# Token names carried inside the sorted rows of a mixture-of-experts decoder layer, and the first rows loaded ahead of the second weights

### Which function is being tuned?

```python
x = layernorm(x + attn(x, w_qkv, w_out, gate))
x = layernorm(x + xattn(x, ctx, ctx, mask, Wq, bq, Wk, bk, Wv, bv, Wo, bo))
g = softmax(x @ Wr)                                  # 8 experts
top2_w, top2_idx = top_k(g, 2);  top2_w /= sum(top2_w)
hid = relu(einsum('bsh,ehf->bsef', x, W1))           # W1 (8, 256, 1024)
expert_out = einsum('bsef,efh->bseh', hid, W2)       # W2 (8, 1024, 256)
moe = sum(take(expert_out, top2_idx) * top2_w)
out = layernorm(x + moe)
```

### What was edited?

Each row of `sorted_x` becomes 272 words long: 256 of x2 and then the token's name as a float. In the attention block GpSimd copies the rows and the names into a wider buffer (`named`) before it scatters them; the scatters to `home_of_row`, its clearing and the 24 loads from it are gone, and GpSimd reads the name from the loaded row with four small operations a tile (`take_homes`). A row that belongs to no token carries a name past the tokens. At the start of the expert block the rows of tile 1 are now loaded ahead of the first weights of tile 1 and the second weights of tile 0. The table of half-filled tiles is worked out by VectorE at the end of the attention block. The unread matmuls at the end of the attention block go from 150 to 90, and 40 are issued at the start of the expert block.

```diff
-FILL_END = 150
-FILL_START = 0
+FILL_END = 90
+FILL_START = 40
...
-        self.xin = sb("xin", [P, 2, TILE // P, D], F32)
+        self.xin = sb("xin", [P, 2, TILE // P, ROW], F32)          # ROW = 272
...
-            if has(i, -3):
-                if i == 3:
-                    pool.wait_ge(names_cleared, 16)
-                for k in range(TOP):
-                    for t in range(TT):
-                        pool.indirect_dma_start(R.name_d, bass.IndirectOffsetOnAxis(ap=slot[:, k, t:t + 1], axis=0),
-                                                R.homes[:, k, (i - 3) * TT + t:(i - 3) * TT + t + 1], None)\
-                            .then_inc(R.named, 16)
...
             if has(i, -2):
+                tokens = slice((i - 2) * TT, (i - 1) * TT)
+                wait(pool, C.ln_done, i - 1)
+                wait(pool, scattered, 16 * TOP * TT * (i - 2))
+                pool.tensor_copy(named[:, :, :, D], R.homes[:, :, tokens])
+                for k in range(TOP):
+                    last = pool.tensor_copy(named[:, k, :, 0:D], x2[:, tokens])
+                last.then_inc(carried, 1)
 
                 wait(pool, slot_ready, i - 1)
+                wait(pool, carried, i - 1)
...
-                        pool.indirect_dma_start(R.xs_d, bass.IndirectOffsetOnAxis(ap=slot[:, k, t:t + 1], axis=0),
-                                                x2[:, (i - 2) * TT + t], None).then_inc(scattered, 16)
+                        pool.indirect_dma_start(R.xs_d,
+                                                bass.IndirectOffsetOnAxis(ap=slot[:, k, t:t + 1], axis=0),
+                                                named[:, k, t], None).then_inc(scattered, 16)
...
         route(B - 1, 5)
+        # the 21 VectorE operations of single_tiles() stand here now, at the end of the attention block
...
         def load_x(j, u):
             wait(sp, t_done, j - 1)
+            wait(sp, home_read, j - 1)
...
         sp.wait_ge(R.scattered, 16 * TOP * TT * B)
         load_x(0, 0)
+        load_x(1, 1)
         load_w1(1)
-        load_x(1, 1)
         load_w2(0)
 
         def step(j, u, i):
-            if j == 0:
-                sp.wait_ge(lone_ready, 1)
             if j + 2 < NTILE:
                 load_w1(j + 2)
             if j + 1 < NTILE:
                 load_w2(j + 1)
             if j + 2 < NTILE:
                 load_x(j + 2, u)
-            if j == 0:
-                sp.wait_ge(R.named, 16 * TOP * TT * B)
-            load_home(j, u)
...
-        for k in range(TOP):
-            for t in range(TT):
-                pool.indirect_dma_start(R.name_d, bass.IndirectOffsetOnAxis(ap=R.slot[:, k, t:t + 1], axis=0),
-                                        R.homes[:, k, (B - 1) * TT + t:(B - 1) * TT + t + 1], None)\
-                    .then_inc(R.named, 16)
+        def take_homes(j):
+            wait(pool, home_read, j)
+            pool.wait_ge(x_in[j % 2], 16 * (j // 2 + 1))
+            name, mine = xin[:, j % 2, 0:blocks(j), D], apart[:, j, 0:blocks(j)]
+            c.link(pool.tensor_scalar(away[:, 0:blocks(j)], name, float(TOP * B * S), None, ALU.is_ge))
+            c.link(pool.tensor_tensor(away[:, 0:blocks(j)], away[:, 0:blocks(j)], mine, ALU.mult))
+            c.link(pool.tensor_tensor(away[:, 0:blocks(j)], name, away[:, 0:blocks(j)], ALU.add))
+            pool.tensor_copy(home[:, j, 0:blocks(j)], away[:, 0:blocks(j)]).then_inc(home_read, 1)
+
+        for j in range(2):
+            take_homes(j)
 
         def step(j, u, i):
+            if j + 2 < NTILE:
+                take_homes(j + 2)
             pool.wait_ge(y_evac, j + 1)
-            pool.wait_ge(home_in[u], 16 * (j // 2 + 1))
+            pool.wait_ge(home_read, j + 1)
...
-        pe.wait_ge(tables_ready, 1)
+        nothing = R.zeros[:].bitcast(BF16)
         for _ in range(FILL_START):
-            pe.matmul(ph[:, 3, 0:P], identf[:], identf[:], start=True, stop=True)
+            pe.matmul(ph[:, 3, 0:P], nothing[:, 0:P], nothing[:, 0:P], start=True, stop=True)
+
+        pe.wait_ge(tables_ready, 1)
...
         last.then_inc(w1_low, 1)
-        single_tiles()
         evac_x(0, 0)
```

More of the change, by code:

```diff
@@ L27 @@
 TILE = 256
+ROW = 272
 BLOCKS = B * S * TOP // P + E - 1
@@ L120, in sb @@
             return ctx.enter_context(nc.sbuf_tensor(n, shape, dt))
-        self.homes = sb("homes", [P, TOP, NT], I32)
+        self.homes_i = sb("homes_i", [P, TOP, NT], I32)
+        self.homes = sb("homes", [P, TOP, NT], F32)
+        self.nowhere = sb("nowhere", [P, 1], I32)
+        self.single_f = sb("single_f", [P, 2, SINGLES], F32)
         self.slot = sb("slot", [P, TOP, TT], I32)
@@ L128, in __init__ @@
         self.run = sb("run", [P, E], F32)
-        self.zeros = sb("zeros", [P, D], F32)
+        self.zeros = sb("zeros", [P, ROW], F32)
         self.unscale = sb("unscale", [P, E, 2], F32)
@@ L146, in __init__ @@
         self.scattered = sem("scattered")
-        self.named = sem("named")
         self.slot_ready = sem("slot_ready")
@@ L161, in __init__ @@
         self.room = sb("room", [P, E], F32)
-        self.home_d = nc.dram_tensor("home_y", (TOP * B * S + E * ROOM + TILE, D), F32, kind="Internal").ap()
-        self.name_d = nc.dram_tensor("home_of_row", (E * ROOM + TILE, 1), I32, kind="Internal").ap()
-        self.xs_d = nc.dram_tensor("sorted_x", (E * ROOM + TILE, D), F32, kind="Internal").ap()
+        self.home_d = nc.dram_tensor("home_y", (TOP * B * S + NTILE * TILE, D), F32, kind="Internal").ap()
+        self.xs_d = nc.dram_tensor("sorted_x", (E * ROOM + TILE, ROW), F32, kind="Internal").ap()
 class Stream:
@@ L222, in __init__ @@
         self.wo = sb("wo", [P, KT, D], F32)
-        self.src = R.xin[:, cross]
+        self.src = R.xin[:, cross, :, 0:D]
         self.xT = sb("xT", [P, KT, S], F32)
@@ L316, in attention @@
     source_f = R.source_f
+    key_owner = sb("key_owner", [P, 2 * E], F32)
+    key_source = sb("key_source", [P, 2 * E], F32)
+    key = sb("key", [P, 2 * E], F32)
     rows_i = sb("rows_i", [P, B * S // TILE], I32)
@@ L319, in attention @@
     stage = R.raw1[:, 0]
+    named = R.raw1[:, 1, 0:TOP * TT * ROW].rearrange("p (k t d) -> p k t d", k=TOP, t=TT)
     raw = R.raw1[:, 1].rearrange("p (m k n) -> p m k n", m=4, k=KT)
@@ L339, in attention @@
     slot = R.slot
-    unnamed = sb("unnamed", [P, (E * ROOM + TILE) // P], I32)
     wr = sb("wr", [P, KT, E], F32)
@@ L380, in attention @@
     largest_all_ready = sem("largest_all_ready")
-    scale_chain = sem("scale_chain")
     logits_read = sem("logits_read")
@@ L387, in attention @@
     rest_ready = sem("rest_ready")
-    room_cleared = sem("room_cleared")
+    cleared = sem("cleared")
+    carried = sem("carried")
     owner_ready = sem("owner_ready")
     slot_ready = R.slot_ready
-    names_cleared = sem("names_cleared")
     scattered = R.scattered
@@ L469, in iteration @@
         def iteration(i, odd):
-            if i == 1:
-                sp.dma_start(R.name_d.rearrange("(p n) o -> p (n o)", p=P), unnamed[:]).then_inc(names_cleared, 16)
             if i == B:
                 sp.dma_start(R.xs_d[E * ROOM:E * ROOM + TILE].rearrange("(n p) d -> p n d", p=P),
-                             zeros[:].unsqueeze(1).to_broadcast((P, TILE // P, D))).then_inc(mask_written, 16)
+                             zeros[:].unsqueeze(1).to_broadcast((P, TILE // P, ROW))).then_inc(mask_written, 16)
             if has(i, -1):
@@ L508, in iteration @@
                     sp.dma_start(R.xs_d[bass.ds(row, P + S)].rearrange("(n p) d -> p n d", p=P),
-                                 R.zeros[:].unsqueeze(1).to_broadcast((P, (P + S) // P, D))).then_inc(room_cleared, 16)
+                                 R.zeros[:].unsqueeze(1).to_broadcast((P, (P + S) // P, ROW))).then_inc(cleared, 16)
         schedule(iteration)
@@ L549, in _ @@
         setup.link(pool.tensor_copy(R.tile_no[:], tile_no_i[:]))
-        setup.link(pool.iota(R.homes[:], pattern=[[B * S, TOP], [P, NT]], base=0, channel_multiplier=1))
-        setup.link(pool.iota(unnamed[:], pattern=[[1, (E * ROOM + TILE) // P]], base=TOP * B * S,
-                             channel_multiplier=(E * ROOM + TILE) // P))
+        setup.link(pool.iota(R.homes_i[:], pattern=[[B * S, TOP], [P, NT]], base=0, channel_multiplier=1))
+        setup.link(pool.tensor_copy(R.homes[:], R.homes_i[:]))
+        setup.link(pool.iota(R.nowhere[:], pattern=[[1, 1]], base=TOP * B * S, channel_multiplier=1))
+        setup.link(pool.tensor_copy(zeros[:, D:D + 1], R.nowhere[:]))
         setup.link(pool.iota(expert_no_i[:], pattern=[[1, E]], base=0, channel_multiplier=0))
@@ L618, in iteration @@
             if has(i, -2):
+                tokens = slice((i - 2) * TT, (i - 1) * TT)
[5 more added lines that the diff above has]
+                last.then_inc(carried, 1)
                 wait(pool, slot_ready, i - 1)
+                wait(pool, carried, i - 1)
                 if i - 2 == B - 1:
-                    pool.wait_ge(room_cleared, 16 * E)
```

(87 more changed lines are left out.)

### What did one profiled run look like?

The page is one execution under the profiler, slowest core; times in us unless marked ns, Lnnn a source line. Parts: engine busy times, 40 slices in busy tenths (PEclk is TensorE's granted clock), DMA queues, the critical chain, the costliest instruction groups (busy, mean ns, idle before and its releaser), DMA issues. The chain is left out here.

```text
span 851.6 us, 16729 instructions
## 1 busy us (share of the span) xinstructions
PE 674.1 (79%) x6344; PEld 531.6 (62%) x6344; DVE 594.5 (70%) x1261; ACT 363.1 (43%) x624; POOL 194.1 (23%) x224
## 2 busy tenths in 40 slices
PE   4259689888888987988897877653799999999940
PEld 3136467666666765766665544352599989999930
DVE  3563666686686775875866626344899988999866
ACT  1004134444345344443443451401566665576614
POOL 2312022115223241261160230312011211211210
PEclk9578889999999999999999998866799999999975
DMA  4755875565777749747655150627978888987562
GB/s 136 87 110 138 119 114 101 109 79 125 131 125 87 126 96 143 91 109 126 77 113 107 40 75 2 135 55 188 270 250 280 297 275 272 297 284 252 184 222 99
DMA packets 105078, 126.07 MB, mean 148 GB/s; under 512 B 13864, under 2 KB 94408, under 8 KB 105000
## 3 DMA queue, kind: packets, MB, share of 16 engines
q1 hardware_dynamic: 89208, 98.12, 53.6%
q10 hardware_dynamic: 11360, 17.57, 7.0%
q0 software_dynamic: 4432, 9.33, 3.0%
HBM read 84.51 MB, written 14.91 MB: 117 GB/s over the span
## 5 line engine op out<-in xcount | busy, mean ns | idle before, releaser
L957 ACT ACTIVATE p<-ps 128x384 f32<-128x384 f32 (+1 forms) x256 | 131.8, 543 | 97.6 <-PE ps L718 50.2
L1112 DVE TENSOR_REDUCE cross_mx<-pm 128x2 f32<-128x512 f32 x128 | 84.3, 686 | 56.6 <-PE pm L682 56.5
L1623 PE MATMUL ph<-xTt,w 128*128 128x256 f16 (+1 forms) x1152 | 111.0, 258 | 0.0
L1635 PE MATMUL py<-w,hid 128*128 128x256 f16 x936 | 105.9, 273 | 0.0
L1623 PEld LDWEIGHTS ph<-xTt,w 128*128 128x128 f16 x1152 | 97.7, 100 | 10.3
L1635 PEld LDWEIGHTS py<-w,hid 128*128 128x128 f16 x936 | 91.2, 98 | 10.4
L1115 DVE TENSOR_REDUCE self_mx<-pm 128x3 f32<-128x384 f32 x128 | 68.3, 553 | 32.8 <-PE pm L687 31.5
L1673 ACT ACTIVATE hid<-ph 128x512 f16<-128x512 f32 (+1 forms) x96 | 49.6, 517 | 82.4 <-PE ph L1623 82.4
L1592 POOL DMA_INDIRECT home_y<-yt,home x39 | 37.4, 958 | 191.5 <-DVE yt L1817 187.0
L686 PE MATMUL pm<-self_ks,self_qs 96*128 96x128 bf16 (+1 forms) x256 | 50.8, 255 | 28.1 <-DMA self_ks<-self_kp 16.5
L625 POOL DMA_INDIRECT sorted_x<-x,slot x32 | 31.5, 985 | 134.0 <-DVE slot L1261 126.7
(11 more groups left out here) (297 smaller groups left out, 1212.2 us busy)
## 6 DMA issues: line engine op xcount, KB each, us to landing
raw<-w SPq DMA_DIRECT2D x48, 1024.0 KB, 6.2
raw<-w ACTq DMA_DIRECT2D x16, 1024.0 KB, 7.2
self_qs<-self_qp SPq DMA_DIRECT2D x48, 128.0 KB, 4.7
cross_ks<-cross_kp SPq DMA_DIRECT2D x48, 128.0 KB
cross_qs<-cross_qp SPq DMA_DIRECT2D x48, 128.0 KB, 4.6
self_ks<-self_kp SPq DMA_DIRECT2D x42, 128.0 KB, 7.7
yg<-home_y SPq DMA_DIRECT2D x8, 512.0 KB, 7.7
xin<-sorted_x SPq DMA_DIRECT2D x15, 256.0 KB, 6.4
```

What stands on the lines that cost most here:

```text
L957: act.activation(p[:, h % (2 * FOUR), 0:n], ps[:, h % 2, 0:n], ACT.Exp).then_inc(exp_done, 1)
L1112: last = dve.tensor_reduce(T.mx[:, :, h], bank.rearrange("p (t k) -> p t k", t=TT), X, ALU.max)
L1623: last = pe.matmul(o, w1[:, u, a, k, f * P:(f + 1) * P], xT[:, u, b, k, 0:n_rows], start=(n == k == 0), stop=(n == len(PRODUCTS) - 1 and k ...
L1635: last = pe.matmul(py[:, u, t * D:(t + 1) * D], hid[:, u, a, f, t * P:(t + 1) * P], w2[:, j % 3, b, f], start=(f == n == 0), stop=(f == FT ...
```

### How long did it take before?

| | before |
|---|---|
| median of 3 runs | 854.0 us (852.33 to 854.87) |
| profiled execution, its own time | 853.34 us |
| span in the trace | 851.6 us |
| mean granted TensorE clock | 0.914 |
| busy: TensorE matmul / VectorE / ScalarE / GpSimd | 79% / 70% / 43% / 23% |
| DMA over the span | 126.07 MB, mean 148 GB/s |
| packets under 512 B | 13864 |

### What did the forecast say?

From 640 us TensorE (10.00 of 10 us busy) and VectorE (9.83) were taken as full, so gain meant starting that part earlier. +2 at the meeting and -6 after it gave about -4: 850.0 us, range 846.0 to 854.0.

### Faster or slower?

New time over old: 0.985, so faster.

The changed kernel takes 839.6 us (median of 4 runs, 837.6 to 846.4) against 853.9 us of the kernel before, run beside it: ratio 0.985, 95% interval 0.981 to 0.989.

A forecast was written before the change was run, and what follows sets the result against it.

The forecast's parts named there:

- the sum: Whole kernel: +2 us where the blocks meet and -6 after it, about -4 in all.
- In the attention block I count zero: Attention block: GpSimd loses 28 small scatters, gains two row copies a batch, but mostly waits for others; 0 us.
- +2 where the blocks meet: Between the blocks: VectorE, given the table of about 4.4 us, ends at about 581.1; experts open about 2 us later.
- -6 after the meeting: Start of the experts: first tile begins and tile 2's rows come 5 to 6 us earlier relative to the block's start.
- One-word packets crowd it: Wait for tile 2's rows, 5.20 us: bandwidth, DMA share 1.04 at only 231 GB/s; the one-word packets go.
- Removing small transfers in the steady part buys nothing: Experts from 640 us: TensorE busy 10.00 of 10 us, VectorE 9.83, so removing small transfers there gains nothing.
- The rival of a full 4.4 us at the meeting and a lower clock: Meeting costs 4.4 us, first tiles run at lower clock, loads stay bandwidth-bound: 857 us; chance of slower 0.08.

### Why was the prediction wrong, and where it was right?

The forecast was 850.0 us, the measured time 839.6 (from 853.9). The direction was right; the size was off by a factor of 3.6.

**The main cause was not in the sum.** In the traces 8.35 of the 16.1 us come from the start of the program, before anything that the sum looked at; the timed runs put this part at 6 to 8 of the measured 14.3 us (0.7% between the changed kernel and the one made to end with the second set of routines, 0.95% for the iota). In the kernel before, GpSimd's first affine select started 8.87 us late, waiting for nothing that the profile names, and TensorE's first matmul, at 10.29 us, waited for it; after the change these were 0.49 and 1.91 us. The reason lies in the execution before: the all-reduce over partitions leaves a second set of GpSimd routines in place, and new GpSimd code in the expert block (an iota for a table of places, ahead of the reading of the names) brings the first set back, so that the next execution finds it. Adding a single unread iota at that place to the kernel before removed the wait and gave 844.4 us beside 851.2 without it (ratio 0.9905, 0.9877 to 0.9933); adding an unread all-reduce at the end of the changed kernel brought a wait of 8.66 us back and gave 847.0 us (ratio 0.992 instead of 0.985). The Trainium skill, "GPSIMD Engine Reference", section "Instruction dispatch", says that the first call to a freshly loaded kernel pays a load of about 6 us with no profile instruction for it. The traces agree in kind, and in size for the all-reduce in the attention block (5.8 us). For the first set they show more, 7.8 us in the expert block of the changed kernel and 8.6 us at the start of the kernel before, and 9.4 us for an all-reduce added behind the last scatters of results. That the set outlives the execution is what these runs add.

**"In the attention block I count zero."** This is the step that failed: the block's start came 8.35 us earlier. The step weighed only what GpSimd loses (28 small scatters) and gains (two row copies a batch) there. Nothing speaks against it for that part: from the first maximum to the last scatter the traces differ by 1.6 us, less than kernels with nearly the same instructions differ among themselves (below). What it missed was that the block's length also hangs on the state in which the execution before leaves GpSimd.

**"+2 where the blocks meet."** Wrong: -0.4. The step took TensorE's unread matmuls to end last before the change, and VectorE, with the table moved to it, after the change. VectorE did end later, at 571.17 us, but neither engine was the last. The line of the last scatter of rows in the kernel before:

```profile
574.79 0.96 POOL L625 DMA_INDIRECT sorted_x<-x,slot  x1 [0.30 <-issue]
```

The expert block opened 8.4 us after the start of this scatter before the change and 8.0 after it, while it opened 4.0 us after the end of the unread matmuls before (579.18 to 583.20) and 5.7 after (567.16 to 572.88), and 6.5 us after VectorE's last operation before and 1.7 after. In the kernel before with only the loads' order and the table moved it was 8.8 us after the scatter. The records of the traces name what came last: GpSimd ends the block with a DRAIN, which ended at 582.95 us before the change and at 572.63 after it, and all engines went on within 0.3 us. The last packet of the scatters had landed at 580.00 and 570.77 us. In all eight traces the block opens 0.25 us after the end of this DRAIN, and the DRAIN ends 1.8 to 1.9 us after the last packet has landed in the five kernels whose rows carry the names, and 3.0 us after it in the three with names apart. So GpSimd's DRAIN, with the landing of the rows ahead of it, set the time, and the two engines' tails had time to spare.

**"-6 after the meeting."** Right in size: tile 1's first product came 19.35 us after the opening instead of 25.21, and the last product 6.5 us earlier. The reasons given were the order of the loads, the table moved away, and the transfers of names. TensorE waits for the rows of tile 2 ahead of tile 1's product. Their load was issued 11.4 us after the opening before the change (594.56) and 11.7 after it (584.57), so nothing made it start earlier; it landed after 13.3 us before and 7.1 after, and that is the whole gain. Moving the loads' order and the table alone in the kernel before left tile 1 at 26.0 us (ratio 0.998, 0.995 to 1.001), and putting the order back in the changed kernel left its time at 839.4 us; the table alone was not put back there. What the runs point to is the transfers of names: with them the loads ran at 52 and 49 GB/s from 12 to 18 us after the opening, at a DMA share of 0.70 to 0.86, without them at 356 to 393 GB/s from 6 to 15 us after the opening and at 329 in the 3 us behind that, and four scatters of names put back into the changed kernel brought a window of 56 GB/s back. (That kernel took 852.0 us, ratio 0.9997; part of it is a load of GpSimd code that lasted 15.67 us beside the stall and held up the rows of tile 2, so its 12.6 us are no measure of the scatters alone.) "One-word packets crowd it" named the right thing but from an average over 20 us, in which the hole of 6 us does not show. The names also held up SyncE, which in the kernel before waited 5.6 us for their landing before it issued further loads. Whether the unread matmuls contribute was not tried alone.

The new code has a price here that the forecast did not count. Rows of the chain of work that ended last in the changed kernel (start us, us, what):

```profile
574.34 7.75 issue
582.09 0.24 POOL apart_i L1600
...
584.57 7.13 DMA xin<-sorted_x
...
591.75 0.69 PE pt L1642 x2
```

The load of GpSimd code lies on that chain: the load of tile 2's rows waits until the names of tile 0 are read, and SyncE stood still for 4.0 us for that. Whether the kernel gains when the code is loaded elsewhere was not tried.

**"Removing small transfers in the steady part buys nothing."** The traces agree: from tile 1's first product to the last one 209.3 us before, 208.6 after, although three of GpSimd's operations on the names of tile 2 took 1.61, 2.14 and 2.19 us for one element a partition while VectorE's operations of 2.35 us on the weights ran, against 0.2 us in a quiet moment.

The rival of a full 4.4 us at the meeting and a lower clock did not come: TensorE's first tile even ran at a granted clock of 1.00 instead of 0.72 (5.40 us instead of 7.43 for 48 matmuls). That the 40 unread matmuls did this is likely but not shown, as they were not taken out alone; with the order of the loads put back they were there too, but TensorE then waited 4.4 us for rows and the same 48 matmuls took 7.41 us. The higher clock bought nothing by itself, as tile 1 then waited 6.08 us for its rows.

### What carries over to other kernels?

Read the first 10 us of the profile as carefully as the stretch that a change touches: a wait of several us on GpSimd that ends on "issue" was a load of code each time here, and the set in place at the end of the program decided whether the next execution paid it at its start. If a kernel uses two kinds of GpSimd operations, return to the kind that it starts with while GpSimd is idle and nothing waits for it. Where engines meet, ask which one's last event is the landing of a transfer, and not only whose instructions end last. For transfers, look at windows of 3 us instead of 20, and set GB/s against the DMA share: what 512 one-word writes did beside large loads was no matter of bytes.

### What did the runs show of the hardware beyond that?

The set of GpSimd routines in place at the end of one execution is found by the next one: in five traces of programs that end with the first set (the changed kernel, three variants of it, the kernel before with an iota) the first affine select waited 0.49 us, and in three that end with the second set 8.66 to 8.87 us.

Beside one-word scatters from GpSimd the large loads themselves were slow: 41 of the 71 packets of 4 KB in flight between 593 and 601 us in the kernel before took 1 to 8 us, where 0.16 us is the median both later in that kernel and in the changed one. In the changed kernel with the four scatters back such packets took up to 2.0 us, and a load of code at the same time made GpSimd wait 15.67 us instead of 8.06; in the kernel before with an iota behind its scatters of names it was 9.72 us.

The attention block, with nearly the same instructions, took from 534.7 us (changed kernel with the order of the loads put back) to 544.8 us (changed kernel with its table of places made in the attention block), counted from the first maximum to the last scatter. The granted clock differs between them; windows of the changed kernel, where this took 535.4 us, and then of the one with the earlier table:

```profile
280.00:420.00 140.00, 123.04 (x1210) 91.11 (x1209) 102.93 (x273) 61.11 (x133) 35.02 (x42) 0.98 0.67 107
```

```profile
280.00:420.00 140.00, 126.82 (x1168) 93.24 (x1167) 99.27 (x254) 60.44 (x131) 33.40 (x40) 0.91 0.66 106
```

The clock fell to its lower level, 1.2 GHz, five times for 3 to 7 us between 289 and 417 us in the second, and twice, for 3 us each, in the first. The kernel before with the added iota shows 0.91 in the same window. The four timed runs of the second kernel spread from 835.4 to 849.5 us, so such a difference of clock may be what separates them. A pair of single times would not show what the wait at the start costs; the traces and the intervals do.
